# Value projections of four groups per product, in the space of one kept FFN pair

## The chip, the cores and the metric

The kernel runs on all 8 cores of one Trainium2 chip, as one program with different tokens on each core. The time is the device time of the slowest core in microseconds (us). Before the change it is 298.73 us, the median of 3 runs (298.31 to 298.83).

## What is computed

One layer on x of 2 x 512 tokens x 512 features: a half-weighted FFN, attention, and a half-weighted FFN again, in float32.

```
x = x + 0.5 * ffn(layernorm(x))
x = x + attn(layernorm(x))
x = x + 0.5 * ffn(layernorm(x))

ffn(x):  nx = rms_normalised(x) * ln_w
         (silu(nx @ gate.T) * (nx @ up.T)) @ down.T          # inner size 1792
attn(h): qkv = h @ w_qkv       # 32 query heads, 8 key/value groups of 4 query heads, 128 per head
         scores = q @ k.T * scale - slope * sqrt(distance), causal
         softmax(scores) @ v, then @ w_o                      # w_o is 4096 x 512
```

## The kernel before

Four cores share one sequence of 512 tokens. Each core computes the first FFN, the keys and the values for all 512 tokens, and the queries, the attention rows, the output projection and the second FFN for its own 128 tokens. Products keep float32 accuracy by a split: each operand is a high part (rounded to the fast format) and a low part (what is left), and a product is three matmuls, high by high, high by low and low by high (function `three`, L923 to L925).

**Weights.** They come from memory in panels of 512 KB through a ring of five `raw` buffers. The list `STREAM` fixes their order. SyncE loads panel w once the low part of panel w-5 has been made. ScalarE then casts the high part (L484), and GpSimd (POOL) or, for panels in `LOW_ON_DVE`, VectorE (DVE) subtracts it from the raw panel, which gives the low part (L401, L709). Every engine works its own list strictly in order, so a cast that waits for its load holds all that ScalarE has behind it. The split parts lie in fixed places. The first FFN (14 chunks, in 7 pairs) uses two pair buffers; at its end they hold the last two pairs, 5 and 6, and these stay there until the second FFN, which begins with them. Two more pair buffers for the second FFN lie over attention's weights.

**Rounds.** Attention runs in rounds i = -2 to 7. In round i TensorE computes the scores of group i+1 (`score`), turns the probabilities of group i (`turn_probs`, three parts, 0 to 2), projects the queries of group i+2 (`project_q`), adds the output projection of group i-1 (`project_out`), weighs the values of group i (`weigh_values`), turns the queries (`turn_q`), and projects the keys (`project_k`) and a value job (`project_v`) at the round's end. Scores and projections go through PSUM banks: `project_*` and `turn_q` share two banks in turn (`free_bank`: a job may write a bank when the job two before it has been read out). A value job reads out through ScalarE (`v_high`, L531 to L534), then DVE (`v_low`); a key job through ScalarE (`k_first`, `k_hi`, L511 and L512), then DVE (`k_lo`, L732). `score` of a group begins when its `k_lo` is made.

DVE scales the exponentials to probabilities (`scale_probs`, L770), in round 6 for group 7 in three pieces: tile 3, tile 2, then tiles 1 and 0. `turn_probs` needs them. ScalarE reads turned probabilities out as `pt_hi` (L550), DVE as `pt_lo` (L775).

Before the change a value job is half of the keys' tokens by two groups (256 columns): two token blocks of 128, each 4 slices of the depth by three matmuls, 24 matmuls in all. There are eight jobs, one at the end of each round -2 to 5.

Of the kernel before, what the change touches and what calls it, by code (L numbers as in the profile page):

```python
# [113 lines left out]
def macaron_program(nc, x_in, w_gu, w_d, ln_w, w_k, w_v, w_q, w_o, dist_in, out):  # L114
    ctx = ExitStack()
    with ctx:
# [81 lines left out]
        v_hi, v_lo, v_last = [], [], []  # L198
        for n in range(2):
            v_at = cursor[0]  # L200
            v_hi.append(place(f"v_hi{n}", [P, QT - 1, 2 * P], F32R))
            v_lo.append(place(f"v_lo{n}", [P, QT - 1, 2 * P], F32R))
            v_last.append(place(f"v_last{n}", [P, 2 * P], F32))
# [252 lines left out]
        def _(act):  # L456
            def high(panel):
# [68 lines left out]
            def v_high(n):  # L526
                m, late = divmod(n, 2)
                act.wait_ge(v_done, n + 1)
                src = pj_bank[JOB["v", n] % 2]
                if late:  # L530
                    act.copy(v_last[m % 2][:, :], src[:, 2 * P:])  # L531
                    act.copy(v_hi[m % 2][:, 2, :], src[:, 0:2 * P]).then_inc(v_hi_done, 1)
                else:
# [842 lines left out]
```

## Time and profile before

| | before |
|---|---|
| median of 3 runs | 298.73 us |
| the profiled execution: its own time | 298.41 us |
| its span (first to last instruction of the slowest core) | 296.6 us |
| spans of the eight cores | 295.6 to 296.6 us |
| TensorE (PE) busy | 291.5 us, 98% of the span |
| VectorE (DVE), ScalarE (ACT), GpSimd (POOL) busy | 140.5, 163.0, 158.7 us |
| DMA | 41.68 MB, mean 141 GB/s |

Busy time is an engine's time with an instruction in it. Matmuls overlap each other in the pipeline, so that what one costs is read from the starts of its neighbours in the timeline, not from its duration. A row of the timeline gives an instruction's start and its duration; in square brackets stands how long the engine was idle before it and what it waited for.

### The profile page before, as it was taken

To read this page: it belongs to the slowest core of one execution; us is meant where nothing else is said; L and a number is where in the kernel's file an instruction comes from. 1 tells how busy PE (TensorE), PEld (TensorE's weight loads), DVE (VectorE), ACT (ScalarE), POOL (GpSimd) and SP (SyncE) were. 2 spreads that over 40 slices of the span, in tenths; PEclk is the share of its full clock that TensorE was granted. 3 is DMA by queue.
4 is the path that set the end of the run, shared out by engine and by line. 5 is a ranking of instruction groups with operands and counts; after the bars stand their busy time and mean duration, and the time that the engine had idled before them with its cause. 6 is when DMAs were issued, how large, how long until landed. Compare 5 with 4: busy or idle time off the path is not lost.

```text
span 296.6 us, 4116 instructions; the slowest of 8 cores (295.6 to 296.6 us)
## 1 busy us (share of the span) xinstructions
PE 291.5 (98%) x1548; PEld 249.4 (84%) x1548; DVE 140.5 (47%) x283; ACT 163.0 (55%) x321; POOL 158.7 (54%) x89
## 2 busy tenths in 40 slices
PE   8999999999999999999999999999999999999996
PEld 8888888888888888878888888898989898878875
DVE  4775311101111113683456636664565758366663
ACT  2666242233535443245695777747865858686551
POOL 3645715266785852236098097725955174479400
PEclk9999999999999999999999999999999999999999
DMA  6955614233364644003146338460767246257911
GB/s 178 314 183 172 189 65 139 75 98 124 135 197 101 201 141 141 2 0 87 56 129 175 123 105 243 150 212 24 223 180 206 79 147 207 73 152 239 260 59 35
DMA packets 12259, 41.68 MB, mean 141 GB/s; under 512 B 1488, under 2 KB 1744, under 8 KB 12240
## 3 DMA queue, kind: packets, MB, share of 16 engines
q1 hardware_dynamic: 11952, 41.16, 45.5%
q8 instruction: 12, 0.20, 0.3%
q10 hardware_dynamic: 288, 0.26, 0.3%
q14 instruction: 7, 0.06, 0.1%
HBM read 41.16 MB, written 0.26 MB: 140 GB/s over the span
## 4 chain that ended last, share of the span: by engine, by line
PE 87%; DMA 6%; POOL 4%; ACT 1%; DVE 1%; SPq 1%; issue 0%; ACTq 0%
PE bank L923 22%; PE bank L924 22%; PE bank L925 22%; POOL gu_lo L401 3%; DMA raw<-w_gu_dram 3%; PE bank L1092 3%; PE bank L1127 3%; DMA raw<-w_d_dram 2%; PE bank L1128 2%; PE bank L1132 2%; PE bank L1107 1%; PE bank L1115 1%; PE bank L1051 1%; PE bank L946 1%; PE bank L980 1%; PE bank L1109 1%
## 5 line engine op out<-in xcount | busy, mean ns | idle before, releaser
L401 POOL TENSOR_TENSOR gu_lo<-raw,gu_hi 128x1024 fp32r<-128x1024 f32 x18 | 46.1, 2565 | 43.6 <-ACT gu_hi L484 43.6
L401 POOL TENSOR_TENSOR wq_lo<-raw,wq_hi 128x1024 fp32r<-128x1024 f32 x16 | 38.4, 2421 | 37.0 <-ACT wq_hi L484 37.0
L716 DVE TENSOR_TENSOR hf<-bank,silu 128x512 f32<-128x512 f32 x14 | 9.7, 690 | 65.6 <-ACT silu L504 65.6
L923 PE MATMUL bank<-n_hi,gu_hi 128*128 128x512 f32 (+1 forms) x104 | 39.6, 381 | 0.0
L924 PE MATMUL bank<-n_lo,gu_hi 128*128 128x512 f32 (+1 forms) x104 | 39.6, 381 | 0.0
L925 PE MATMUL bank<-n_hi,gu_lo 128*128 128x512 f32 (+1 forms) x104 | 39.6, 381 | 0.0
L504 ACT ACTIVATE silu<-bank 128x512 f32<-128x512 f32 x14 | 8.4, 597 | 47.7 <-PE bank L925 46.9
L923 PE MATMUL bank<-d_hi,h_hi 128*128 128x512 f32 (+1 forms) x72 | 28.3, 393 | 0.0
L925 PE MATMUL bank<-d_hi,h_lo 128*128 128x512 f32 (+1 forms) x72 | 27.7, 384 | 0.0
L924 PE MATMUL bank<-d_lo,h_hi 128*128 128x512 f32 (+1 forms) x72 | 27.6, 384 | 0.0
L484 ACT CAST gu_hi<-raw 128x1024 fp32r<-128x1024 f32 x22 | 22.8, 1051 | 3.6 <-DMA raw<-w_gu_dram 3.6
L925 PEld LDWEIGHTS bank<-n_hi,gu_lo 128*128 128x128 f32 x104 | 19.6, 188 | 3.8
L923 PEld LDWEIGHTS bank<-n_hi,gu_hi 128*128 128x128 f32 x104 | 19.6, 188 | 3.7
L924 PEld LDWEIGHTS bank<-n_lo,gu_hi 128*128 128x128 f32 x104 | 19.6, 188 | 3.6
L541 ACT ACTIVATE scores<-scores,neg_max 128x512 f32<-128x512 f32 (+3 forms) x32 | 17.8, 559 | 6.7 <-DVE neg_max L758 6.7
L758 DVE CUSTOM_DVE_ANT_0 scores<-bank,dist 128x512 f32<-128x512 f32 (+3 forms) x32 | 14.4, 486 | 12.4 <-PE bank L925 12.4
L775 DVE TENSOR_TENSOR pt_lo<-bank,pt_hi 128x512 fp32r<-128x512 f32 (+2 forms) x24 | 13.2, 554 | 13.5 <-ACT pt_hi L550 13.3
L770 DVE TENSOR_SCALAR scores<-scores,row_inv 128x512 f32<-128x512 f32 (+3 forms) x32 | 19.3, 661 | 0.4
L923 PE MATMUL bank<-wv_hi,n_hi 128*128 128x256 f32 x64 | 18.1, 284 | 0.0
L924 PE MATMUL bank<-wv_lo,n_hi 128*128 128x256 f32 x64 | 18.1, 283 | 0.0
L925 PE MATMUL bank<-wv_hi,n_lo 128*128 128x256 f32 x64 | 18.1, 283 | 0.0
L401 POOL TENSOR_TENSOR wo_lo<-raw,wo_hi 128x1024 fp32r<-128x1024 f32 x7 | 16.9, 2412 | 0.0
(187 smaller groups left out, 745.8 us busy)
## 6 DMA issues: line engine op xcount, KB each, us to landing
raw<-w_gu_dram SPq DMA_DIRECT2D x23, 512.0 KB, 4.3
raw<-w_q_dram SPq DMA_DIRECT2D x16, 512.0 KB, 4.4
raw<-w_o_dram SPq DMA_DIRECT2D x16, 512.0 KB, 4.6
raw<-w_d_dram SPq DMA_DIRECT2D x12, 512.0 KB, 5.1
raw<-w_k_dram SPq DMA_DIRECT2D x4, 512.0 KB, 4.5
raw<-w_v_dram SPq DMA_DIRECT2D x4, 512.0 KB, 3.7
raw<-w_gu_dram SPq DMA_DIRECT2D x2, 256.0 KB, 5.1
x_others<-x_dram SPq DMA_DIRECT2D x2, 256.0 KB, 7.8
```

The lines of the kernel that those rows point to most:

```text
L401: pool.tensor_tensor(lo, raw[w % RING][:, :], f(hi), ALU.subtract).then_inc(low_pool_done, 1)
L484: act.copy(panel_parts(panel)[0], raw[w % RING][:, :]).then_inc(high_done, 1)
L541: act.activation(s, s, ACT.Exp, bias=neg_max[:, g % 2, t:t + 1], scale=-1.0, accum_out=row_sum[:, g % 2, t:t + 1]).then_inc(exp_done, 1)
L716: dve.tensor_tensor(hf[c % 2][:, :], ffn_u[c % 2][:, :], silu[c % 2][:, :], ALU.mult).then_inc(h_done, 1)
L758: dve.tensor_tensor_reduce(scores[g % 2][:, SCORE_AT[t]:SCORE_AT[t + 1]], s_bank[u % 2][:, 0:w], dist[:, SEQ - w:SEQ], SCALE * 2.0 ** -g, ...
L770: dve.tensor_scalar(s, s, row_inv[:, g % 2, t:t + 1], None, ALU.mult).then_inc(probs_ready, 1)
L775: dve.tensor_tensor(pt_lo[g % 2][:, part], pt_bank[(3 * g + n) % 2][:, 0:PT_AT[n + 1] - PT_AT[n]], f(pt_hi[g % 2][:, part]), ALU.subtract) ...
L923: pe.matmul(dst, w_hi, m_hi, start=first, stop=False)
L924: pe.matmul(dst, w_hi, m_lo, start=False, stop=False)
L925: return pe.matmul(dst, w_lo, m_hi, start=False, stop=last)
L1092: ins = pe.transpose(dst[:, at * P:(at + 1) * P], scores[g % 2][:, SCORE_AT[t] + j * P:SCORE_AT[t] + (j + 1) * P], ident[:, :])
L1127: pe.matmul(y_bank[:, :], flat(o_hi[g % 2], h), w_hi[:, h, :], start=False, stop=False, skip_group_check=True)
```

## The change

A value job now takes one token block of 128 by four groups (512 columns): 4 slices by three matmuls, 12 in all. There are again eight jobs, four for each half ("quad") of the groups. Job 0 stands in round -2, jobs 1, 2 and 3 in round -1, and jobs 4 to 7 in rounds 0 to 3; rounds 4 and 5 have none. The weights of a quad take 8 KB per partition for each part instead of 4 KB. They lie where pair 5 of the FFN was kept (`gu_hi1`, `gu_lo1`), and the values of the first quad partly in that pair's `d_hi1` and `d_lo1`. So pair 5 is loaded and split anew: `gu2 1 0` at the end of round 4, `gu2 1 1` and `d2 1` at the end of round 5. The second FFN begins with pair 6. Four value panels of 512 KB are loaded, as before.

```diff
-for step, panel in zip(range(6, 13), [("k", 0), ("q", 0, 0), ("q", 0, 1), ("v", 0), ("o", 0, 0), ("o", 0, 1)]):
+for step, panel in zip([6, 7, 8, 9, 10, 12, 13], [("k", 0), ("q", 0, 0), ("q", 0, 1), ("o", 0, 0), ("o", 0, 1), ("v", 0), ("v", 1)]):
+QUAD = NG // 2
+VALUE_JOBS = {-2: [0], -1: [2, 3], 0: [4], 1: [5], 2: [6], 3: [7]}
...
-    values = [("v", g // 2)] if g % 2 == 0 and g < NG else []
+    values = {-1: [("v", 2), ("v", 3)], 4: [("gu2", 1, 0)], 5: [("gu2", 1, 1), ("d2", 1)]}.get(i, [])
...
-PAIRS2 = [NPAIR - 2, NPAIR - 1] + list(range(NPAIR - 2))
-HELD2 = [(NPAIR - 2) % 2, (NPAIR - 1) % 2]
-BUFFER2 = [(HELD2 + [2, 3])[s % 4] for s in range(NPAIR)]
+PAIRS2 = [NPAIR - 1] + list(range(NPAIR - 1))
+BUFFER2 = [s % 4 for s in range(NPAIR)]
...
+        jobs += [("q", g)] + ([("v", 1)] if g == 1 else []) + [("qt", g), ("k", g)] + [("v", n) for n in VALUE_JOBS.get(g - 2, [])]
...
+        wv_hi = place("wv_hi", [P, KT, QUAD * P], F32R, cursor[0] - 3 * wv_bytes)
+        wv_lo = place("wv_lo", [P, KT, QUAD * P], F32R, cursor[0] - wv_bytes)
...
+                elif kind == "v":
+                    act.wait_ge(*((gu_done, NC - 2) if n < 2 else (v_done, QT)))
+                elif kind == "gu2" and n == 1:
+                    act.wait_ge(v_done, NG)
+                elif kind == "d2" and n == 1:
+                    act.wait_ge(pv_done, QUAD)
...
             def project_v(n):
-                for b in range(2):
-                    tokens = slice((2 * late + b) * P, (2 * late + b + 1) * P)
-                    for k in range(KT):
-                        ins = three(dst[:, 2 * P * b:2 * P * (b + 1)], n_hi[:, k, tokens], n_lo[:, k, tokens],
-                                    wv_hi[:, k, :], wv_lo[:, k, :], k == 0, k == KT - 1)
+                quad, b = divmod(n, QT)
+                tokens = slice(b * P, (b + 1) * P)
+                for k in range(KT):
+                    if k % 2 == 0:
+                        ready(("v", 2 * quad + k // 2))
+                    ins = three(dst[:, :], n_hi[:, k, tokens], n_lo[:, k, tokens], wv_hi[:, k, :], wv_lo[:, k, :], k == 0,
+                                k == KT - 1)
...
+                if i == -1:
+                    project_v(1)
                 if -2 < i < NG - 2:
                     turn_q(i + 2)
                 if i + 2 < NG:
                     project_k(i + 2)
-                    project_v(i + 2)
+                for n in VALUE_JOBS.get(i, []):
+                    project_v(n)
```

Three places show what this moves. In the rows, names carry buffer numbers, and the square brackets the semaphores that an instruction waits for. Lines 923, 924, 925, 1051 and 1077 of the kernel before are 930, 931, 932, 1061 and 1087 of the changed one.

TensorE at the end of round 5, before: the last key matmul of group 7, the value job, and the first scores of round 6.

```order
L925 MATMUL bank0<-n_hi_63,wk_lo_87 128x512
L923 MATMUL bank1<-wv_hi_82,n_hi_63 128x256 [waits q_lo_done,low_pool_done]
L924 MATMUL bank1<-wv_lo_83,n_hi_63 128x256
L925 MATMUL bank1<-wv_hi_82,n_lo_64 128x256
...
L923 MATMUL bank2<-k_hi_100,q_hi_115 128x512 [waits biased,q_lo_done,k_lo_done]
L924 MATMUL bank2<-k_lo_101,q_hi_115 128x512
L925 MATMUL bank2<-k_hi_100,q_lo_116 128x512
```

The same place now:

```order
L930 MATMUL bank1<-n_hi_63,wk_hi_86 128x512
L931 MATMUL bank1<-n_lo_64,wk_hi_86 128x512
L932 MATMUL bank1<-n_hi_63,wk_lo_87 128x512
L930 MATMUL bank2<-k_hi_100,q_hi_115 128x512 [waits biased,q_lo_done,k_lo_done]
L931 MATMUL bank2<-k_lo_101,q_hi_115 128x512
L932 MATMUL bank2<-k_hi_100,q_lo_116 128x512
```

The 24 value matmuls between the keys and the scores that wait for `k_lo_done` are gone. The end of round 4 looks the same.

TensorE in round -1, before: the last scores (L1077), the turned queries (L1051) and the keys of group 1.

```order
L1077 MATMUL bank3<-k_first_102,q_first_114 128x128 [waits biased]
L1051 MATMUL bank1<-ident_49,q_rows_113 128x128 [waits q_rows_done,v_lo_done]
L1051 MATMUL bank1<-ident_49,q_rows_113 128x128 [waits q_rows_done]
L923 MATMUL bank0<-n_hi_63,wk_hi_86 128x512 [waits q_rows_done,low_pool_done]
L924 MATMUL bank0<-n_lo_64,wk_hi_86 128x512
```

The same place now:

```order
L1087 MATMUL bank3<-k_first_102,q_first_114 128x128 [waits biased]
L930 MATMUL bank1<-wv_hi_76,n_hi_63 128x512 [waits low_pool_done,v_lo_done]
...
L932 MATMUL bank1<-wv_hi_76,n_lo_64 128x512
L1061 MATMUL bank0<-ident_49,q_rows_113 128x128 [waits q_rows_done]
L930 MATMUL bank1<-n_hi_63,wk_hi_86 128x512 [waits v_lo_done,low_pool_done]
L931 MATMUL bank1<-n_lo_64,wk_hi_86 128x512
```

Value job 1 now writes bank 1, and the keys of group 1 follow in the same bank with only `turn_q` between; they wait for the `v_lo` of that job. Before, `turn_q` had the bank of value job 0, and the keys that of the queries.

ScalarE from the end of round 5 into round 6, before: the keys' and values' read-out, one weight cast, and then the probabilities.

```order
L511 ACTIVATE k_first_102<-bank0 128x128 [waits k_done]
L512 ACTIVATE k_hi_100<-bank0 128x512
L531 COPY v_last1_110<-bank1 128x256 [waits v_done]
L532 CAST v_hi1_108<-bank1 128x256
L484 CAST wo_hi_over_n_96<-raw4_71 128x1024 [waits raw_in4,v_done,k_done]
L550 CAST pt_hi0_119<-bank4 128x512 [waits pt_done]
```

The same place now:

```order
L523 ACTIVATE k_first_102<-bank1 128x128 [waits k_done]
L524 ACTIVATE k_hi_100<-bank1 128x512
L496 CAST gu_hi1_73<-raw0_67 128x1024 [waits raw_in0,v_done]
L496 CAST d_hi1_80<-raw1_68 128x1024 [waits raw_in1,pv_done]
L496 CAST wo_hi_over_n_96<-raw2_69 128x1024 [waits raw_in2,v_done,k_done]
L558 CAST pt_hi0_119<-bank4 128x512 [waits pt_done]
```

Two casts of the pair that is loaded anew stand ahead of the one that was there; POOL makes the three low parts in the same order.

## Rows read from the trace of the kernel before

**Rows 1.** Busy time by stretch, rounds 0 to 5: PE, PEld, DVE, ACT, POOL, clock, DMA.

```profile
140.00:230.00 90.00, 90.00 (x539) 79.54 (x538) 51.46 (x123) 63.24 (x145) 54.35 (x22) 1.00 0.51 152
```

**Rows 2.** The page's costliest groups: count, busy us, mean ns, idle before.

```profile
L923 PE MATMUL bank<-wv_hi,n_hi 128*128 128x256 f32 x64 | 18.1, 284 | 0.0
L484 ACT CAST gu_hi<-raw 128x1024 fp32r<-128x1024 f32 x22 | 22.8, 1051 | 3.6 <-DMA raw<-w_gu_dram 3.6
```

**Rows 3.** Timeline of rounds -2 and -1: start us, duration us, engine, line.

```profile
135.37 0.28 PE L923 MATMUL bank<-wv_hi,n_hi 128*128 128x256 f32 x1
138.12 0.28 PE L925 MATMUL bank<-wv_hi,n_lo 128*128 128x256 f32 x1
138.24 0.40 PE L923 MATMUL bank<-k_hi,q_hi 128*128 128x512 f32 x1
138.44 0.59 ACT L534 CAST v_hi<-bank 128x512 fp32r<-128x512 f32 x1 [2.10 <-PE bank L925]
139.46 0.39 PE L923 MATMUL bank<-wq_hi,own_hi 128*128 128x512 f32 x1
142.22 0.28 PE L923 MATMUL bank<-k_hi,q_hi 128*128 128x256 f32 x1
142.94 0.63 PE L1051 MATMUL bank<-ident,q_rows 128*128 128x128 f32 x4
143.32 0.47 PE L923 MATMUL bank<-n_hi,wk_hi 128*128 128x512 f32 x1
```

**Rows 4.** Timeline of the end of round 5.

```profile
241.03 0.39 PE L925 MATMUL bank<-n_hi,wk_lo 128*128 128x512 f32 x1
241.25 0.28 PE L923 MATMUL bank<-wv_hi,n_hi 128*128 128x256 f32 x1
241.63 0.59 ACT L512 ACTIVATE k_hi<-bank 128x512 fp32r<-128x512 f32 x1
242.25 0.69 DVE L732 SCALAR_TENSOR_TENSOR k_lo<-bank,k_hi 128x512 fp32r<-128x512 f32 x1 [2.20 <-ACT k_hi L512]
242.86 1.28 DVE L709 TENSOR_TENSOR wo_lo<-raw,wo_hi 128x1024 fp32r<-128x1024 f32 x1
```

**Rows 5.** Timeline of the start of round 0.

```profile
149.04 0.40 PE L923 MATMUL bank<-k_hi,q_hi 128*128 128x512 f32 x1
151.03 0.42 DVE L747 TENSOR_TENSOR v_lo<-bank,v_hi 128x256 fp32r<-128x256 f32 x1
151.52 0.48 PE L923 MATMUL bank<-wq_hi,own_hi 128*128 128x512 f32 x1
```

**Rows 6.** Timeline: POOL and DVE at work together, rounds 1 and 6.

```profile
177.85 1.42 DVE L709 TENSOR_TENSOR wo_lo<-raw,wo_hi 128x1024 fp32r<-128x1024 f32 x1
178.22 3.31 POOL L401 TENSOR_TENSOR wk_lo<-raw,wk_hi 128x1024 fp32r<-128x1024 f32 x1
246.00 2.41 POOL L401 TENSOR_TENSOR wo_lo_over_n<-raw,wo_hi_over_n 128x1024 fp32r<-128x1024 f32 x1 [2.94 <-ACT wo_hi_over_n L484]
247.51 1.18 DVE L770 TENSOR_SCALAR scores<-scores,row_inv 128x512 f32<-128x512 f32 x1
```

**Rows 7.** Timeline of rounds 5 and 6.

```profile
235.93 4.77 POOL L401 TENSOR_TENSOR wo_lo_over_q<-raw,wo_hi_over_q 128x1024 fp32r<-128x1024 f32 x2 [9.13 <-ACT wo_hi_over_q L484]
245.98 0.59 ACT L550 CAST pt_hi<-bank 128x512 fp32r<-128x512 f32 x1
249.82 0.42 DVE L770 TENSOR_SCALAR scores<-scores,row_inv 128x384 f32<-128x384 f32 x1
250.75 0.55 DVE L770 TENSOR_SCALAR scores<-scores,row_inv 128x256 f32<-128x256 f32 x2
251.53 2.39 POOL L401 TENSOR_TENSOR wo_lo_over_n<-raw,wo_hi_over_n 128x1024 fp32r<-128x1024 f32 x1 [3.12 <-ACT wo_hi_over_n L484]
251.62 0.93 PE L1092 MATMUL bank<-ident,scores 128*128 128x128 f32 x7
```

**Rows 8.** All loads into the ring, from issue to landing.

```profile
DMA to landing us min/median/max: 3.2/4.5/11.0
```

More of the change, by code:

```diff
@@ L103, in job_list @@
 def job_list():
-    jobs = [("q", 0), ("qt", 0), ("k", 0), ("v", 0), ("q", 1), ("qt", 1), ("k", 1), ("v", 1)]
-    for g in range(2, NG):
-        jobs += [("q", g), ("qt", g), ("k", g), ("v", g)]
+    jobs = []
+    for g in range(NG):
+        jobs += [("q", g)] + ([("v", 1)] if g == 1 else []) + [("qt", g), ("k", g)] + [("v", n) for n in VALUE_JOBS.get(g - 2, [])]
     return {job: n for n, job in enumerate(jobs)}, jobs
@@ L160, in macaron_program @@
         gu_lo = [place(f"gu_lo{n}", [P, 2, 2, KT, P], F32R) for n in range(2)]
-        d_hi = [place(f"d_hi{n}", [P, 2, D], F32R) for n in range(2)]
-        d_lo = [place(f"d_lo{n}", [P, 2, D], F32R) for n in range(2)]
+        wv_bytes = 4 * KT * QUAD * P
+        wv_hi = place("wv_hi", [P, KT, QUAD * P], F32R, cursor[0] - 3 * wv_bytes)
+        wv_lo = place("wv_lo", [P, KT, QUAD * P], F32R, cursor[0] - wv_bytes)
+        d_hi, d_lo, d_at = [], [], []
+        for n in range(2):
+            d_at.append(cursor[0])
+            d_hi.append(place(f"d_hi{n}", [P, 2, D], F32R))
+            d_lo.append(place(f"d_lo{n}", [P, 2, D], F32R))
         wq_at = cursor[0]
@@ L168, in macaron_program @@
         wq_lo = place("wq_lo", [P, KT, GH * P], F32R)
-        wv_hi = place("wv_hi", [P, KT, 2 * P], F32R)
-        wv_lo = place("wv_lo", [P, KT, 2 * P], F32R)
+        past_wq_at = cursor[0]
+        cursor[0] += 4 * 4 * D
         third_at = cursor[0]
@@ L196, in macaron_program @@
         xc = [place(f"xc{n}", [P, D], F32, xc_at + 4 * D * n) for n in range(2)]
[L198 to L203, printed above, removed]
+        v_at, v_bytes = cursor[0], 4 * (QT - 1) * QUAD * P
+        v_hi = [place("v_hi0", [P, QT - 1, QUAD * P], F32R, d_at[1]), place("v_hi1", [P, QT - 1, QUAD * P], F32R)]
+        v_lo = [place("v_lo0", [P, QT - 1, QUAD * P], F32R, past_wq_at), place("v_lo1", [P, QT - 1, QUAD * P], F32R)]
+        v_last = [place("v_last0", [P, QUAD * P], F32, d_at[1] + v_bytes), place("v_last1", [P, QUAD * P], F32)]
         xn = [place(f"xn{n}", [P, D], F32, v_at + 4 * D * n) for n in range(2)]
@@ L526, in v_high @@
             def v_high(n):
-                m, late = divmod(n, 2)
+                quad, b = divmod(n, QT)
                 act.wait_ge(v_done, n + 1)
[L529 to L533, printed above, removed]
-                    act.copy(v_hi[m % 2][:, 0:2, :], src[:, :]).then_inc(v_hi_done, 1)
+                dst = v_hi[quad][:, b, :] if b < QT - 1 else v_last[quad][:, :]
+                act.copy(dst, pj_bank[JOB["v", n] % 2][:, :]).then_inc(v_hi_done, 1)
             def exp(g, t):
@@ L623, in _ @@
                 if i == -1:
+                    v_high(1)
                     q_high(1)
@@ L742, in v_low @@
             def v_low(n):
[L743 removed]
+                quad, b = divmod(n, QT)
+                if b == QT - 1:
+                    return
                 dve.wait_ge(v_hi_done, n + 1)
[L745 to L751 removed]
+                dve.tensor_tensor(v_lo[quad][:, b, :], pj_bank[JOB["v", n] % 2][:, :], f(v_hi[quad][:, b, :]),
+                                  ALU.subtract).then_inc(v_lo_done, 1)
             def bias_max(g, t):
@@ L848, in _ @@
                     bias_max(i + 1, 2)
-                if i + 1 < NG:
-                    v_low(i + 1)
+                for n in VALUE_JOBS.get(i - 1, []):
+                    v_low(n)
                 if i >= 0:
@@ L1110, in weigh_values @@
                     if j == QT - 2:
-                        pe.matmul(o_bank[:, (QT - 1) * P:], v_last[m % 2][:, head], pt_last[g % 2][:, :], start=False,
+                        pe.matmul(o_bank[:, (QT - 1) * P:], v_last[quad][:, head], pt_last[g % 2][:, :], start=False,
                                   stop=False)
@@ L1243, in _ @@
                     project_k(i + 2)
-                    project_v(i + 2)
+                for n in VALUE_JOBS.get(i, []):
+                    project_v(n)
             project_out(NG - 1)
```

41 lines of the change are left out of this document (18 added, 23 removed).

## The prediction

> **What bounds the kernel now.** I read the busy times by stretch first, then the timeline of TensorE where the change cuts, and then, for each wait that the changed order creates, the timeline of the engines that end it. In rounds 0 to 5 TensorE is busy for 90.00 of 90.00 us at the full clock of 1.00, while DVE, ACT and POOL are busy 51, 63 and 54 us [rows 1]. TensorE is the bound, and nothing it needs comes late. So a change pays what it takes from TensorE's own row of matmuls, and costs every wait that it uncovers there. The three other engines are half idle on average; that says nothing about a single place, and it is single places that count here.
>
> **Term 1, the value products.** There are 64 x 3 = 192 matmuls of 256 columns [rows 2]. One job of 24 runs from 135.37 to 138.24, 2.87 us; 12 matmuls of 512 columns, those of a query projection, run from 139.46 to 142.22, 2.76 us [rows 3]. The changed job is 12 matmuls of 512 columns, so it saves 0.11 us, and eight save 0.88 us. Bounds: nothing (if the new job took 2.87), and 0.88 us from these rows, which I take, since the new matmul has the query projection's shape. The Trainium skill, page "TensorE: Matmul & The Clock Gate", section "Back-to-back issue gap", puts the gap of a matmul at its columns over the clock plus 2.5 ns; by that 24 and 12 matmuls would lie some 30 ns apart per job and all eight would save about 0.24 us, an estimate from that page. The rows say 0.88, and the sum goes by the rows.
>
> **Term 2, keys before scores.** In rounds 4 and 5 the value job stood between the key projection and the scores, which wait for the keys' low part. It now stands earlier, so it is neither saved nor paid twice, but its cover is gone. At the end of round 5 the last key matmul starts at 241.03, and the next product could start at 241.25. ScalarE's `k_hi` starts at 241.63 and takes 0.59; DVE's `k_lo` starts at 242.25 and takes 0.69, so it ends at 242.94 [rows 4]. TensorE waits 242.94 - 241.25 = 1.69 us. Until now 2.87 us of value matmuls hid that. It comes twice, at the ends of rounds 4 and 5: 3.38 us. Nothing else is left to hide it, because scores are the next instruction in order.
>
> **Term 3, value job 1 before the keys in round -1.** The keys of group 1 now need the bank that value job 1 has just filled. Read-out starts 0.32 us after the start of a last 256-column matmul (138.12 to 138.44), which lasted 0.28, and so 0.43 after that of a 512-column one, which lasts 0.39. Then come the cast, 0.59 [rows 3], the 0.03 between the two engines, and DVE's 0.69 for a bank [rows 4]: 1.74 us from the last matmul's start. TensorE has 0.22 of that matmul's turn and 0.38 of `turn_q` (142.94 to 143.32) [rows 3] to fill it. It waits 1.74 - 0.60 = 1.14 us.
>
> **Term 4, the query bank in round 0.** `project_q` of group 2 now follows value job 2 in its bank. That job's `v_lo` can begin at 151.03 as before, but with 512 columns it takes 0.69 instead of 0.42 and ends at 151.72; TensorE wants the bank at 151.52 [rows 5]. 0.20 us.
>
> **Term 5, POOL and DVE in round 6.** The pair that is loaded anew costs three loads of 512 KB, three casts of 1.05 us [rows 2] and three splits on POOL of about 2.4 us. On average there is room. The first, at the end of round 4, falls where DVE scales nothing and ScalarE would wait, and costs nothing; without that cover it is 1.05 us. The other two are queued just ahead of round 6, whose chain runs over DVE's scaling. And DVE's scaling and POOL's splits exclude each other. POOL's split from 246.00 ends at 248.41; DVE's scaling that starts inside it, at 247.51, ends at 248.69, 0.28 later. The other way round, DVE's split ends at 177.85 + 1.42 = 179.27, and POOL's, begun at 178.22, takes 3.31 and ends at 181.53, 2.26 after it [rows 6]. So whoever comes second waits for the other's whole instruction. The Trainium skill says the same, page "SBUF — State Buffer", section "Who interferes with whom": DVE's two-port operations and GpSimd share one port pair, an exclusive lock that the first to start holds for its instruction. By that rule the trace agrees; a bandwidth share would give only a fraction of this term.
>
> Followed through, on the clock of the trace with round 5 in place: the casts of `gu2 1 1`, `d2 1` and `o 6 0` run back to back from 242.22 to about 245.2, if the last load is there. Its ring slot comes free when POOL's two splits from 235.93 end, at 240.70 [rows 7], and with 3.2 to 4.5 us to land [rows 8] it is there at 243.9 to 245.2. So `pt_hi` of group 6 begins at about 245.1. The scaling of tile 3 begins 1.53 us after `pt_hi` (245.98 to 247.51 [rows 6, 7]), so at 246.6. POOL's split of `gu2 1 1` is held by DVE's split until 242.86 + 1.28 = 244.14 [rows 4], and ends at about 246.5; `d2 1` then runs to 248.9. Tile 3 misses the gap by 0.1 us, waits, and ends at 249.2. Tile 2 comes 1.13 us later (248.69 to 249.82), at 250.3, into POOL's split of `o 6 0`, 249.2 to 251.6, and ends at 251.85. Tiles 1 and 0 come 0.51 later (250.24 to 250.75), at 252.35. The split of `o 6 1` starts 2.84 after tile 3 (248.69 to 251.53), at 252.0, ahead of them by 0.35, and ends at 254.4; with 0.55 for two tiles they end at 254.95. Today they end at 251.30, 0.23 before that split begins and 0.32 before TensorE starts the transposes that need them, at 251.62; the fourth of these, which takes tile 0, stands at about 251.95 [rows 7]. Without this term TensorE would be there at 251.95 - 2.87 + 1.69 = 250.77. With it, at about 255.0: 4.2 us. Bounds: nothing, if no scaling meets a split, and 4.2 if all three do. I take 4.2, as the meeting shown in rows 6 is complete.
>
> **Edits priced at nothing.** The value panels move to steps 12 and 13 of the first FFN; their splits there are covered by the down products. The second FFN starts with pair 6, whose order and loads stay. Rounds 1 to 3 only shift. The casts of value panels 2 and 3 come ahead of `pt_hi` of group 0; that chain has a few tenths of a microsecond to spare in round 0, which the range holds.
>
> **Sum.** -0.88 + 3.38 + 1.14 + 0.20 + 4.2 = +8.0 us on the profiled execution's 298.41 gives 306.4. The median shown is 298.73, 0.32 above that execution, so 306.5 is my forecast. Semaphore times of a few hundredths each are left out.
>
> **Rivals.** (a) Tile 3 misses its gap, but tiles 1 and 0 win their 0.35 us race and end at 252.9: term 5 is 252.85 - 250.77 = 2.1, the time 304.4. For it: the lead rests on four added steps. Against: all come from one engine's fixed order. (b) Tile 3 wins its 0.1 us race at 246.5. Tile 2 then meets the next split, and the last two tiles one more: term 5 is 1.5 to 3.6, the time 303.8 to 305.9. For it: the margin is the smallest here. Against: DVE has to come earlier than the rows have it. (c) The lock costs nothing, because the splits fall elsewhere: term 5 goes, 302.3. Against it: POOL has some 10 us of splits for about 8 us of round. (d) Faster: the waits of terms 2 and 3 stay hidden, and term 1 is left, 297.9. The place is the scores after `project_k`. It decides from the point at which the keys' read-out ends within about 0.2 us of their last matmul's slot; the rows have 1.69. (e) The clock drops in the new waits to the lower of its two levels, 1.2 of 2.4 GHz. Rows 1 show 1.00, but TensorE never waits there, so this trace can't exclude it. As half speed doubles the time, 5 us of matmuls at that level add 5 us: about 311.
>
> **Chances.** Forecast 44 in 100, with its own range 305.6 to 307.4; (a) 22; (b) 13; (c) 10; (d) 5; (e) 4; within 0.2% 2, which needs most of terms 2, 3 and 5 to be wrong together. A measurement can tell about 0.2% (0.6 us) from no change. Faster 0.05, same 0.02, slower 0.93. The range is 302.0 to 307.8: it takes in (a), (b) and (c) and leaves out (d), (e) and a late landing, for which rows 8 have a maximum of 11.0.
>
> **What would show it.** Term 1: 512-column value matmuls 0.23 us apart. Term 2: TensorE idle for about 1.7 us before the first scores of rounds 5 and 6, ended by `k_lo`. Term 3: about 1.1 us idle before the keys in round -1, ended by `v_lo`. Term 5: scalings of 1 to 2.5 us in round 6, each ending 0.2 to 0.6 us after a POOL split, and TensorE idle before the transposes of group 7. The prediction is wrong if TensorE stays busy through the ends of rounds 4 and 5, or if the scalings of round 6 run at 0.3 to 0.5 us while the time still rises.

## The result, and the profile after

The changed kernel takes 307.64 us (median of 4 runs, 306.98 to 308.89), the kernel before 298.52 us beside it (4 runs). The ratio is 1.0304, with a 95% interval of 1.0274 to 1.0334: slower by 9.1 us. Forecast were 306.5 us, in a range of 302.0 to 307.8. The profiled execution took 307.65 us with a span of 305.5 us; the spans of its cores are 303.2 to 305.5 us. Executions in which the cores of a die ran longer at a lower mean granted clock are left out of all medians and ratios.

To see where the 9 us lie, I cut each core's time at matmuls that both kernels have: the first of the key projections, then the first 512-column score matmul of each group 0 to 7, then the first of the six matmuls that keep TensorE warm behind round 7. The lengths are differences of starts in the timeline, as medians over the eight cores, in us.

| stretch | before | after | difference |
|---|---|---|---|
| first keys to scores of group 0 (value job 0) | 5.71 | 5.54 | -0.17 |
| scores 0 to 1 (round -1; one value job, now three) | 10.80 | 17.23 | +6.43 |
| scores 1 to 2 (round 0) | 13.81 | 13.64 | -0.17 |
| each of the three behind it (rounds 1 to 3) | 16.25 | 16.08 | -0.17 |
| scores 5 to 6 (round 4; one value job, now none) | 16.25 | 15.10 | -1.15 |
| scores 6 to 7 (round 5; the same) | 16.25 | 15.27 | -0.98 |
| scores 7 to the warm matmuls (rounds 6 and 7) | 16.11 | 21.41 (19.82 to 22.52) | +5.30 |
| from there to the end of the last matmul | 33.22 | 33.26 | +0.04 |

They add up to 8.8 us. All are the same on all cores to 0.1 us, except the last two: rounds 6 and 7 of the changed kernel differ as the brackets say, and the last stretch is up to 0.6 us longer on single cores of both kernels. The waits of TensorE in the changed kernel, on its slowest core (the page of waits: instruction that waited, what it waited for, us in total, times, longest):

```profile
PE bank L930 <- DVE k_lo L741: 3.2, 2, 1.6
PE bank L1102 <- DVE scores L776: 1.7, 1, 1.7
PE bank L1126 <- DVE pt_lo L781: 1.1, 1, 1.1
...
PE bank L930 <- DVE v_lo L756: 1.1, 1, 1.1
```

None of these four stands in the kernel before, where TensorE was busy for all of the 90 us from 140 to 230 us [rows 1]. The timeline at the places that the prediction names (rounds -2 to 0, and the end of round 5):

```profile
135.09 0.39 PE L930 MATMUL bank<-wv_hi,n_hi 128*128 128x512 f32 x1
137.81 0.39 PE L930 MATMUL bank<-k_hi,q_hi 128*128 128x512 f32 x1
...
144.87 0.40 PE L932 MATMUL bank<-wv_hi,n_lo 128*128 128x512 f32 x1
145.31 0.58 ACT L542 CAST v_hi<-bank 128x512 fp32r<-128x512 f32 x1 [1.53 <-PE bank L932]
145.93 0.69 DVE L756 TENSOR_TENSOR v_lo<-bank,v_hi 128x512 fp32r<-128x512 f32 x1 [2.96 <-ACT v_hi L542]
146.76 0.47 PE L930 MATMUL bank<-n_hi,wk_hi 128*128 128x512 f32 x1 [1.05 <-DVE v_lo L756]
...
157.00 0.69 DVE L756 TENSOR_TENSOR v_lo<-bank,v_hi 128x512 fp32r<-128x512 f32 x1
157.74 0.50 PE L930 MATMUL bank<-wq_hi,own_hi 128*128 128x512 f32 x1
...
244.90 2.36 POOL L409 TENSOR_TENSOR wo_lo<-raw,wo_hi 128x1024 fp32r<-128x1024 f32 x1
245.27 0.39 PE L932 MATMUL bank<-n_hi,wk_lo 128*128 128x512 f32 x1
245.87 0.59 ACT L524 ACTIVATE k_hi<-bank 128x512 fp32r<-128x512 f32 x1
246.50 0.69 DVE L741 SCALAR_TENSOR_TENSOR k_lo<-bank,k_hi 128x512 fp32r<-128x512 f32 x1 [2.19 <-ACT k_hi L524]
247.24 0.50 PE L930 MATMUL bank<-k_hi,q_hi 128*128 128x512 f32 x1 [1.58 <-DVE k_lo L741]
```

The first two rows hold value job 0: 2.72 us for 12 matmuls, where 24 took 2.87 [rows 3]. The others are the waits of terms 3, 4 and 2: each reads a bank out through ScalarE, then VectorE, and TensorE has nothing else to do. (The POOL row is for later.) Round 6, with POOL, VectorE's scaling of group 7 and TensorE:

```profile
247.47 3.12 POOL L409 TENSOR_TENSOR gu_lo<-raw,gu_hi 128x1024 fp32r<-128x1024 f32 x1 [0.22 <-ACT gu_hi L496]
248.26 0.68 DVE L764 CUSTOM_DVE_ANT_0 scores<-bank,dist 128x512 f32<-128x512 f32 x1
250.53 2.42 POOL L409 TENSOR_TENSOR d_lo<-raw,d_hi 128x1024 fp32r<-128x1024 f32 x1
251.75 1.49 DVE L776 TENSOR_SCALAR scores<-scores,row_inv 128x512 f32<-128x512 f32 x1
252.88 2.60 POOL L409 TENSOR_TENSOR wo_lo_over_n<-raw,wo_hi_over_n 128x1024 fp32r<-128x1024 f32 x1
254.36 1.33 DVE L776 TENSOR_SCALAR scores<-scores,row_inv 128x384 f32<-128x384 f32 x1
256.08 0.39 PE L1126 MATMUL bank<-pt_lo,v_hi 128*128 128x256 f32 x1 [1.12 <-DVE pt_lo L781]
256.08 2.35 POOL L409 TENSOR_TENSOR wo_lo_over_n<-raw,wo_hi_over_n 128x1024 fp32r<-128x1024 f32 x1 [0.60 <-ACT wo_hi_over_n L496]
256.14 2.63 DVE L776 TENSOR_SCALAR scores<-scores,row_inv 128x256 f32<-128x256 f32 x2
258.63 1.33 PE L1102 MATMUL bank<-ident,scores 128*128 128x128 f32 x5 [1.71 <-DVE scores L776]
```

Each scaling ends 0.2 to 0.35 us behind a POOL split that ran when it began: 253.24 behind 252.95, 255.69 behind 255.48, and the two tiles of the third at 258.77 behind 258.43. Before, they took 1.18, 0.42 and 0.55 us [rows 6, 7]. TensorE waits 1.12 us for `pt_lo`, which stands behind tile 2 on VectorE, and 1.71 us for tile 1. What comes then was not in the sum. The same stretch in windows (us; PE, PEld, DVE, ACT, POOL busy with counts; granted clock; DMA share; GB/s), on the slowest core:

```profile
255.00:257.50 2.50, 0.83 (x4) 0.52 (x4) 2.46 (x4) 1.58 (x3) 1.90 (x2) 1.00 0.66 216
257.50:260.00 2.50, 1.37 (x6) 1.36 (x7) 1.90 (x4) 0.59 (x2) 0.93 (x1) 0.57 0.62 180
260.00:262.50 2.50, 2.50 (x7) 1.81 (x7) 1.13 (x2) 0.48 (x1) 0.00 (x0) 0.50 0.56 223
262.50:265.00 2.50, 2.50 (x12) 2.31 (x11) 0.42 (x1) 0.54 (x2) 0.00 (x0) 0.56 0.02 7
```

From the second wait on the granted clock is at 0.50, the lower of its two levels (1.2 of 2.4 GHz), for some 7 us. It fell on seven of the eight cores of this execution, on five for 3.4 us and on two for 6.8 us; on core 1 it stayed at 1.00 in this stretch, and that core needs 19.82 us from the scores of group 7 to the warm matmuls, the slowest 22.52. It is not the same in every run: a mean granted clock of 0.994 or less over the whole span stands at 7, 5, 6 and 5 of the eight cores in the four runs.

### The profile page after: what moved, and what is told of

The parts are those of the page before. It is cut to its first block, busy times and chain, and to the rows that moved or that the text cites. A ratio compares the mean times of both kernels' runs of the same rounds, so it can differ in the third digit from the quotient of the medians.

```text
span 305.5 us, 3940 instructions; the slowest of 8 cores (303.2 to 305.5 us)
## 1 busy us (share of the span) xinstructions
PE 293.5 (96%) x1452; PEld 246.4 (81%) x1452; DVE 141.8 (46%) x281; ACT 165.7 (54%) x320; POOL 167.2 (55%) x92
## 4 chain that ended last, share of the span: by engine, by line
PE 86%; DVE 4%; DMA 4%; ACT 4%; POOL 2%; issue 0%; ACTq 0%
PE bank L930 22%; PE bank L932 22%; PE bank L931 22%; PE bank L1102 3%; DMA lnw_col<-ln_w_dram 2%; PE bank L1139 2%; PE bank L1138 2%; PE bank L1143 2%; DVE scores L776 2%; POOL wo_lo_over_q L409 2%; PE bank L987 2%; DMA raw<-w_o_dram 1%; PE bank L1118 1%; PE bank L1126 1%; ACT n_hi L505 1%; PE bank L1061 1%
## 5 line engine op out<-in xcount | busy, mean ns | idle before, releaser
L409 POOL TENSOR_TENSOR gu_lo<-raw,gu_hi 128x1024 fp32r<-128x1024 f32 x20 | 52.4, 2625 | 49.1 <-ACT gu_hi L496 49.1
L496 ACT CAST gu_hi<-raw 128x1024 fp32r<-128x1024 f32 x24 | 25.0, 1052 | 3.1 <-DMA raw<-w_gu_dram 3.0
L776 DVE TENSOR_SCALAR scores<-scores,row_inv 128x512 f32<-128x512 f32 (+3 forms) x32 | 22.1, 749 | 0.4
L409 POOL TENSOR_TENSOR d_lo<-raw,d_hi 128x1024 fp32r<-128x1024 f32 x7 | 16.8, 2398 | 3.4 <-ACT d_hi L496 3.4
L496 ACT CAST wq_hi<-raw 128x1024 fp32r<-128x1024 f32 x16 | 16.2, 1065 | 0.0
L558 ACT CAST pt_hi<-bank 128x512 fp32r<-128x512 f32 (+2 forms) x24 | 11.4, 474 | 8.1 <-PE bank L1102 8.0
```

Source lines behind the costliest of these rows:

```text
L409: pool.tensor_tensor(lo, raw[w % RING][:, :], f(hi), ALU.subtract).then_inc(low_pool_done, 1)
L496: act.copy(panel_parts(panel)[0], raw[w % RING][:, :]).then_inc(high_done, 1)
L558: act.copy(pt_hi[g % 2][:, PT_AT[n]:PT_AT[n + 1]], src[:, 0:w]).then_inc(pt_hi_done, 1)
L776: dve.tensor_scalar(s, s, row_inv[:, g % 2, t:t + 1], None, ALU.mult).then_inc(probs_ready, 1)
```

## The experiments

All have five rounds. Runs of one group share their runs of the kernel before, whose medians lie between 298.37 and 299.54 us, so ratios are compared. The stretches are those of the table above, medians over the eight cores. "Round 6 on" is the stretch from the scores of group 7 to the warm matmuls. Stretches come from the one profiled execution, so that "round 6 on" also depends on how many cores' clocks fell in it.

| kernel | us | ratio (95%) | round -1 | round 4 | round 5 | round 6 on |
|---|---|---|---|---|---|---|
| before | | 1 | 10.80 | 16.25 | 16.25 | 16.11 |
| changed | 307.64 | 1.0304 (1.0274 to 1.0334) | 17.23 | 15.10 | 15.27 | 21.41 |
| e1_reload_early | 303.65 | 1.0135 (1.0115 to 1.0155) | 17.22 | 15.10 | 15.26 | 16.21 |
| e2_keys_first | 307.21 | 1.0266 (1.0240 to 1.0293) | 17.21 | 13.40 | 15.30 | 21.72 |
| e3_v1_after_keys | 307.66 | 1.0280 (1.0259 to 1.0302) | 16.06 | 15.10 | 15.26 | 19.80 |
| e4_fill | 305.82 | 1.0263 (1.0241 to 1.0284) | 17.21 | 15.10 | 15.23 | 19.87 |
| e5_no_split | 304.76 | 1.0186 (1.0159 to 1.0213) | 17.22 | 15.10 | 15.26 | 16.63 |
| e6_all | 300.97 | 1.0090 (1.0078 to 1.0103) | 16.06 | 14.38 | 15.24 | 16.80 |
| e7_all_halves | 302.26 | 1.0139 (1.0123 to 1.0154) | 16.56 | 14.41 | 15.29 | 16.80 |
| e8_late_split | 305.42 | 1.0257 (1.0226 to 1.0289) | 17.23 | 13.40 | 13.47 | 21.86 |
| e9_all_covered | 300.40 | 1.0042 (1.0022 to 1.0062) | 16.07 | 14.39 | 14.24 | 16.34 |
| e10_level | 299.12 | 1.0001 (0.9985 to 1.0017) | 16.06 | 14.07 | 14.53 | 15.56 |
| e11_ahead | 302.23 | 1.0094 (1.0054 to 1.0134) | 16.06 | 13.40 | 16.93 | 16.72 |
| e12_down_late | 298.63 | 0.9997 (0.9984 to 1.0011) | 16.06 | 13.40 | 14.47 | 15.57 |

**Term 5 and the pair that is loaded anew.** Two kernels take it apart: one loads the pair earlier, one keeps loads and casts and leaves out POOL's splits of the pair in round 6 (all but 8 of 1024 columns), so that its output lacks that pair's low parts.

```diff
-    values = {..., 4: [("gu2", 1, 0)], 5: [("gu2", 1, 1), ("d2", 1)]}
+    values = {..., 3: [("d2", 1)], 4: [("gu2", 1, 0), ("gu2", 1, 1)]}     # e1_reload_early
...
+                if panel in (("gu2", 1, 1), ("d2", 1)):                    # e5_no_split
+                    pool.tensor_tensor(lo[0:8 columns], raw[0:8 columns], hi[0:8 columns], ALU.subtract)
```

> The changed kernel, with the pair that is loaded anew coming one to two rounds earlier: its down panel at the end of round 3, both gate-and-up panels at the end of round 4, none in round 5. Theory (the two splits of the pair in round 6 hold VectorE's scaling of group 7, and TensorE's wait there lets its clock fall): the scalings of group 7 take 0.3 to 1.2 us again, the wait before the transposes of group 7 goes, the granted clock of round 6 stays at 1.00 on all cores, and the time falls from 307.6 by the 3.7 us of round 6 and by 1 to 2.6 us of clock, to 301.3 to 302.9 us. Rival 1 (round 6 is late because its scores start late, the pair is innocent): 306 to 308. Rival 2 (the splits only move the harm to rounds 4 and 5): 304 to 306, with waits on the scalings in round 5.

> The changed kernel, with POOL's splits of gu2 1 1 and d2 1 cut from 1024 columns to 8; loads and casts stay. The second FFN uses the high parts of pair 5 in place of its low parts, in as many matmuls. Theory (VectorE's scaling waits for whole POOL splits): the wait before the transposes of group 7 falls from 1.7 to at most 0.3 us and that for pt_lo from 1.1 to at most 0.2, with the clock at 1.00; 302.5 to 303.8 us. Rival (what delays round 6 is ScalarE, whose two more casts and one late load push pt_hi of group 6 back by 1.1 us): the waits stay above 1.5 us in all, 305 to 307 us.

e1: round 6 on takes 16.17 to 16.26 us on all eight cores, the clock keeps 1.00 there, and 5.0 us go (1.69% of 298.5). The timeline of its round 6, core 0:

```profile
247.14 3.10 POOL L409 TENSOR_TENSOR wo_lo_over_n<-raw,wo_hi_over_n 128x1024 fp32r<-128x1024 f32 x1 [0.26 <-ACT wo_hi_over_n L496]
250.40 0.49 DVE L776 TENSOR_SCALAR scores<-scores,row_inv 128x512 f32<-128x512 f32 x1
252.38 0.42 DVE L776 TENSOR_SCALAR scores<-scores,row_inv 128x384 f32<-128x384 f32 x1
253.31 0.55 DVE L776 TENSOR_SCALAR scores<-scores,row_inv 128x256 f32<-128x256 f32 x2
254.10 2.39 POOL L409 TENSOR_TENSOR wo_lo_over_n<-raw,wo_hi_over_n 128x1024 fp32r<-128x1024 f32 x1 [3.86 <-ACT wo_hi_over_n L496]
```

All scalings lie between two splits and take their own 0.42 to 0.55 us. e5: three cores reach 16.2 us and two more 16.6 to 16.7, with both casts still on ScalarE, so that the splits, not the casts, are what cost. The clock keeps 1.00 in this stretch, and no core waits for a scaling ahead of the transposes any more. By its ratio the kernel stands at 304.1 us, a little above what was expected, since on the other three cores (17.4 to 18.8) something else is late. On the slowest, core 3:

```profile
251.37 1.05 ACT L500 CAST wo_hi_over_n<-raw 128x1024 fp32r<-128x1024 f32 x1 [2.87 <-DMA raw<-w_o_dram]
252.32 0.58 ACT L562 CAST pt_hi<-bank 128x512 fp32r<-128x512 f32 x1
```

There the load of `o 6 0` lands late, and `pt_hi` stands behind its cast; on the other two ScalarE waits 1.90 and 1.44 us for the same load. It shows on some cores only, at 1 to 2.6 us. e1, which has the panels elsewhere, has none of it, so it is likely a second cost of the pair, through the ring of loads; no run changes the loads alone. The lock is the larger part on most cores.

**The clock.**

```diff
+                    if g == NG - 2 and j == QT - 2:  fill(4)      # weigh_values, ahead of the wait for pt_lo
+                    if g == NG - 1 and n == 0 and t == 1:  fill(7)  # turn_probs, ahead of the wait for tile 1
```

> The changed kernel, with matmuls that nothing reads in TensorE's two waits of round 6: 4 of 512 columns ahead of the wait for the last pt_lo of group 6, 7 ahead of the wait for tile 1 of group 7. Theory (the clock falls because TensorE stands still there): the granted clock of round 6 stays at 1.00 on all eight cores, the stretch from the scores of group 7 to the first matmul kept warm takes 19.7 to 20.0 us everywhere, as on the one core of the changed kernel whose clock held, and not 21.2 to 22.5; 7.0 to 8.0 us over the kernel before (the changed kernel is 9.1 over it). Rival (the clock falls for another reason, such as the load of the engines together): 21 to 22.5 us on most cores, 9 to 9.5 over.

The clock stays at 1.00 on all eight cores in this stretch, and it takes 19.8 to 19.9 us on seven of them, as on core 1 of the changed kernel; on core 3 it takes 21.0 at full clock, since a load lands late (ScalarE waits 2.53 us for `o 6 0`). The windows of its slowest core that answer to those above:

```profile
257.50:260.00 2.50, 2.38 (x12) 1.60 (x11) 2.50 (x3) 0.59 (x1) 2.11 (x1) 1.00 0.77 205
260.00:262.50 2.50, 2.50 (x16) 2.14 (x16) 1.71 (x3) 1.05 (x3) 0.00 (x0) 1.00 0.68 213
```

The scalings come as late as before, only TensorE works through the time. Over the four runs of e4 a mean granted clock of 0.994 or less stands at one core of 32, where the changed kernel has 23 of 32. So it is TensorE's standing still that lets the clock fall there, and the fall costs up to 2.7 us more on a core (22.52 against 19.82). The ratio is 0.4% better, about 1.2 us, but the intervals overlap; the granted clock and the stretches show the effect, not the time.

**Term 3.**

```diff
-VALUE_JOBS = {-2: [0], -1: [2, 3], ...}        # and project_v(1) ahead of turn_q(1)
+VALUE_JOBS = {-2: [0], -1: [1, 2, 3], ...}     # behind project_k(1)
```

> The changed kernel, with value job 1 behind the keys of group 1 in round -1 instead of ahead of turn_q, so that the keys take the bank of the queries and each value job has another job between itself and the next user of its bank. Theory: the 1.05 us wait on v_lo goes, with the 0.2 us of restart around it, and nothing else changes: 307.6 - 1.2 = 306.4 us. Rival (the wait moves on to the next user of the bank, value job 3 or the queries of group 2): 307.4 to 307.8.

Round -1 falls from 17.23 to 16.06 us on every core: the wait and its restart (the second matmul behind it starts 0.31 us after the first, not 0.23), 1.17 us, go, and no other stretch takes them. The time does not show it (1.0280 against 1.0304, intervals overlap). Part of that is the first FFN: the first keys of the profiled run's slowest core come at 136.01 us where the other seven have 131.2 to 133.3. The stretch decides here, not the time. (The 19.80 us of round 6 are no gain of this edit: TensorE's waits there are as long as in the changed kernel, but in this execution the clock fell there on two cores only. In the three other runs 6, 7 and 7 cores show a mean of 0.994 or less.)

**Term 2.**

```diff
-                if i >= 0:
+                if i >= 0 and i not in (4, 5):
                     weigh_values(i)
...
                     project_k(i + 2)
+                if i in (4, 5):
+                    weigh_values(i)
```

> The changed kernel, with weigh_values moved behind turn_q and project_k in rounds 4 and 5 (read-outs in the same order), so that 1.80 us of matmuls stand where TensorE waits 1.58 us for k_lo, twice. Theory (terms add up, the two waits are worth 1.74 us each): both waits go, 307.6 - 3.5 = 304.1 us. Rival 1 (the wait of round 6 is set by the splits and casts at fixed places, so that it grows by what round 5 gains): 305.9. Rival 2 (the later read-out of the weighed values holds the output projection or the scaling): no gain, 307 to 308.

Round 4 falls by 1.70 us to 13.40, as the theory has it, and round 5 keeps its 15.3. The wait for `k_lo` is gone there too; a new one stands at its start (timeline, core 3):

```profile
230.57 2.39 POOL L410 TENSOR_TENSOR wo_lo<-raw,wo_hi 128x1024 fp32r<-128x1024 f32 x1
230.85 3.18 DVE L723 TENSOR_TENSOR wo_lo<-raw,wo_hi 128x1024 fp32r<-128x1024 f32 x1
233.96 0.68 DVE L769 CUSTOM_DVE_ANT_0 scores<-bank,dist 128x512 f32<-128x512 f32 x1
234.70 0.39 PE L937 MATMUL bank<-k_hi,q_hi 128*128 128x256 f32 x1 [1.46 <-DVE neg_max L769]
```

VectorE's split of `o 4 1` begins 0.28 us after POOL's and waits for it: 3.18 us instead of 1.2. The bias behind it, and the scores that need it, come late. Neither the theory nor a rival had this place. And round 6 gives most of the gain of round 4 back, as rival 1 has it: on the four cores whose clock holds it takes 21.01 us, not 19.82. Counted from the first keys, the scores of group 7 start 1.7 us earlier than in the changed kernel, but TensorE gets past its wait for tile 1 only 0.5 us earlier. The next kernel tests the meeting of the two splits by VectorE's split alone:

```diff
+                if i == 5:
+                    low(("o", 4, 1))      # behind bias_max(6, 0), no longer at the end of round 4
```

> e2_keys_first with VectorE's split of the panel o 4 1 taken from the end of round 4 and put behind the bias of the last tile in round 5. In e2_keys_first the stretch from the scores of group 6 to those of group 7 kept its 15.3 us: that split, 3.18 us long, lay against one of POOL from 230.57 to 232.96, and held the bias, and TensorE waited 1.46 us for that. Theory (it is the lock at a new place): this stretch falls from 15.3 to 13.5 to 13.9 us, 1.4 to 1.8 us under e2_keys_first. Rival (what holds the stretch is the later start of the bias through the order of the read-outs): 15.0 to 15.3 us.

Round 5 falls to 13.47 us: the lock it was. With terms 1 and 2 alone, 16.25 - 2.87 = 13.38 is what such a round needs, so the waits for `k_lo` were worth 1.7 and 1.9 us. The time follows little (1.0257 against 1.0266), as round 6 stays at 21 to 24 us: on the three cores whose clock holds it takes 21.0 to 21.6.

**All together, and term 1 by itself.**

```diff
+                if i in (5, 6):
+                    turn_probs(i, 0)
+                    turn_probs(i, 1)
+                    score_high_first(i + 1)   # k_hi x q_hi and k_hi x q_lo of tiles 3 and 2, then those with k_lo
```

> All waits mended at once: value job 1 behind the keys (as in e3_v1_after_keys), the pair loaded earlier (as in e1_reload_early), and in rounds 5 and 6 two steps that take the place of the lost cover: the first two turned parts of the probabilities go ahead of the scores, and the scores of tiles 3 and 2 begin with the four products that need only k_hi, those with k_lo behind them. Theory: the waits ahead of the scores shrink from 1.58 to at most 0.3 us, all other waits of the changed kernel go, and what is left is the 0.15 to 0.17 us that each of eight value jobs saves: 1.0 us under the kernel before, ratio 0.996 to 0.998. Rival 1 (round 6 begins earlier against POOL's splits, VectorE's scaling is held): 0 to 1.5 us over it. Rival 2 (the scores come no earlier by it): 2 us over.

> e6_all with each value product of 512 columns cut into two of 256, so that a value job has 24 matmuls again; everything else stands. Theory (the only gain of the change is the width of the matmuls, 0.15 to 0.17 us for each job): 1.2 to 1.3 us over e6_all, level with the kernel before. Rival (the gain of e6_all over the kernel before, if any, comes from its new order): no difference to e6_all.

e6 misses its expectation by 3.6 us. The turned probabilities cover the wait for the keys, but until now they covered the read-out of the scores (core 7):

```profile
232.88 0.38 PE L930 MATMUL bank<-k_hi,q_hi 128*128 128x256 f32 x1 [1.16 <-DVE neg_max L763]
```

It is 1.16 us in round 5 and 0.97 in round 6: a cover was moved, not made. e7 differs from e6 only in the width of the value products. It takes 302.26 against 300.97 us, and by stretches 0.17 (job 0) + 0.50 (three jobs in round -1) + 0.15 + 3 x 0.17 = 1.33 us. So eight jobs save 1.3 us, which is the whole of what the change has to give.

**Can it be kept?** Four kernels try. e9 covers the scores' read-out with projections:

> e6_all with a new cover for the wait that it created. There the turned probabilities no longer stood between the scores of tiles 2 and 1, and TensorE waited 1.16 and 0.97 us for the bias of tile 3. Here the first half of the query projection (round 5) and the first half of the output projection (round 6) stand in that place, 1.4 us each. Theory (the read-out of the scores is the wait, and any 1.2 us of other matmuls hide it): the stretch from the scores of group 6 to those of group 7 falls from 15.2 to 13.5 to 13.8 us, that behind it from 16.8 to 15.2 to 15.7, 2.2 to 3.2 us under e6_all's 1.0090 of the kernel before, so a ratio of 0.996 to 1.001. Rival (VectorE's splits and scalings, held by POOL's, set the pace of these two rounds whatever TensorE does): no less than 14.8 and 16.5 us, ratio over 1.006.

It gains 1.0 and 0.5 us in the two rounds, less than expected: 0.4% slower than before. The profile lists no wait of TensorE there any more, but the starts still show 0.4 to 0.5 us of delay in each round ahead of the third part of the turned probabilities.

> The mends that worked, put together: value job 1 behind the keys; the pair loaded earlier (down panel at the end of round 3, first gate-and-up panel in the middle of round 4, second at its end); in round 4 the weighed values behind the keys with the split of o 4 1 put off, as in e8_late_split; at the start of round 6 the two turned parts ahead of the scores, the scores with k_hi first, and half of the output projection ahead of the scores of tiles 1 and 0. Theory (each wait is worth what its stretch showed, and the lock does not come back elsewhere): the stretches of rounds 4, 5 and 6 take 13.4, 14.4 and 15.9 to 16.3 us, all stretches 0.1 to 0.6 us less than before, ratio 0.998 to 1.000. Rival (the splits of POOL and VectorE, moved together, meet in round 5): 15 us or more there, ratio over 1.003.

e10 is level with the kernel before. Round 4 missed by 0.67 us. The timeline of VectorE and POOL there, core 0:

```profile
223.65 5.90 DVE L780 TENSOR_SCALAR scores<-scores,row_inv 128x512 f32<-128x512 f32 x4
...
229.94 0.68 DVE L745 SCALAR_TENSOR_TENSOR k_lo<-bank,k_hi 128x512 fp32r<-128x512 f32 x1
```

```profile
221.72 2.40 POOL L410 TENSOR_TENSOR gu_lo<-raw,gu_hi 128x1024 fp32r<-128x1024 f32 x1 [0.32 <-ACT gu_hi L497]
224.65 4.82 POOL L410 TENSOR_TENSOR wq_lo<-raw,wq_hi 128x1024 fp32r<-128x1024 f32 x2 [0.53 <-ACT wq_hi L497]
```

Again scalings lie against splits, and `k_lo` stands behind them: the four take 5.90 us, where they take 1.28 us if no split gets ahead of any of them (from 175.42 us on the same core) and 3.47 us if one does (from 191.49).

> e10_level with the three panels of the pair placed anew: first gate-and-up panel at the end of round 3, the second and the down panel at the end of round 4. In e10_level POOL split a panel of the pair until 224.12, so that only one of the four scalings of group 5 (223.65 to 229.55) came ahead of POOL's next two splits; q_lo and k_lo stood behind them, and TensorE waited 0.51 us for k_lo. Theory (the lock again: with POOL free at that place most of the scalings run before its splits): that wait goes, the stretch from the scores of group 5 to those of group 6 falls from 14.07 to 13.4 us as in e8_late_split, the others stay, ratio 0.996 to 0.999. Rival (the down panel at the end of round 4 takes the gain back, by ScalarE's cast ahead of the probabilities of group 5 or POOL's split against VectorE's late one): the stretch behind it grows from 14.5 to 15 us or more, ratio 0.9995 or over.

Round 4 goes to 13.40, and round 5 to 16.93: with one panel more ahead of them the loads of `o 5 0` and `o 5 1` come late, and `k_hi` waits behind their casts (core 0).

```profile
244.75 1.04 ACT L497 CAST wo_hi<-raw 128x1024 fp32r<-128x1024 f32 x1 [1.42 <-DMA raw<-w_o_dram]
...
245.87 0.59 ACT L525 ACTIVATE k_hi<-bank 128x512 fp32r<-128x512 f32 x1
246.51 0.50 PE L1105 MATMUL bank<-k_hi,q_hi 128*128 128x512 f32 x1 [1.86 <-ACT k_hi L525]
```

The window behind that wait (columns as above):

```profile
248.00:251.00 3.00, 3.00 (x10) 2.42 (x9) 2.96 (x9) 2.09 (x6) 2.55 (x1) 0.50 0.85 292
```

Here one single wait is enough for the clock: it fell behind these 1.86 us, and on core 4 behind 1.96 us, for 3.4 us each. On the six other cores, where no single wait at this place is above 1.20 us, it stayed at 1.00.

> e11_ahead with the pair's down panel moved from the end of round 4 to round 7, ahead of the last output read-out: the second FFN needs it late. In e11_ahead the stretch of round 4 fell to 13.40 us as expected, but round 5 rose to 15.6 to 17.1: with one panel more in front of them the loads of o 5 0 and o 5 1 waited for the ring, ScalarE's casts waited for those loads, and k_hi stood behind the casts (1.9 us of wait on TensorE). Theory: without that panel round 5 takes 14.4 to 14.6 us again and round 6 15.4 to 15.7, as in e10_level, and round 4 stays at 13.4; all stretches some 0.7 us less than before, ratio 0.996 to 0.999. Rival (the late split of o 4 1 keeps the ring late by itself): round 5 at 15 us or more, ratio over 1.002.

By stretches e12 stands where the theory put it, at 126.91 us from the first keys to the warm matmuls against 127.69 before. The time does not confirm a gain: 298.63 against 298.92 us, ratio 0.9997, interval 0.9984 to 1.0011. It is level with the kernel before; that it is 0.8 us better is shown for those stretches only.

## Why the prediction came out as it did, step by step

The mechanisms were there, but that the total fell into the range is in part luck: some sizes missed, and what they left open was filled by a fall of the clock that the sum put at nothing. The sum's last step is also written wrong: 306.4 + 0.32 is 306.7, not 306.5.

- **Term 1** was mis-sized: -0.88 forecast, -1.3 measured (e7 against e6). The price came from the query projection, 2.76 us for 12 matmuls; the value products lie 0.227 us apart and take 2.72, and the restart at a job's end is shorter too. By the formula that the Trainium skill, page "TensorE: Matmul & The Clock Gate", section "Back-to-back issue gap", has for an isolated matmul (columns over the clock plus 2.5 ns) it would be 0.24 us, an estimate: the trace does not agree. Two matmuls of 256 columns cost 2 x 2.87 / 24 = 0.239 us [rows 3], one of 512 costs 2.72 / 12 = 0.227, so each matmul saved is worth some 12 ns, and the restarts at the ends of jobs the rest.
- **Term 2**, 1.69 us twice: right. Idle time 1.58 us each; whole cost by stretches 1.7 and 1.9.
- **Term 3**, 1.14 us: right. Idle 1.05 us; e3 takes 1.17 away.
- **Term 4**, 0.20 us: right at its place, and worth nothing in the sum. The query projection starts 2.71 us after the scores (157.74 - 155.03) where it was 2.48 [rows 5], 0.23 later. But round 0 as a whole loses the same 0.17 us as rounds 1 to 3, in which this wait doesn't come; in round 0 of before a delay of about the same size stood ahead of the value job, whose first matmul starts 0.38 us after the last one of the keys (159.53 to 159.91) and not 0.23, as in round 1. The step missed that.
- **Term 5**, 4.2 us: the mechanism right, the size 0.5 too large: 19.82 - 16.11 = 3.7 us at full clock. The three scalings end 6.0, 8.45 and 11.5 us after the first score of group 7; the working has 6.25, 8.9 and 12.0 (249.2, 251.85 and 254.95, less 242.95). The order of the meetings is as forecast: tile 3 misses its gap, by 0.15 to 0.33 us on the four cores whose load of `o 6 0` is there in time or nearly so, by more on the others (forecast 0.1); tiles 1 and 0 lose their race. They lose it by 0.06 us (256.08 to 256.14), not 0.35, and by 0.05 to 0.08 on six other cores, so rival (a) was a near thing; on core 5 VectorE starts 0.03 us ahead and its two tiles take 2.73 us all the same. On five cores ScalarE waits 0.2 to 1.75 us for that load, yet on all eight TensorE gets past tile 1 at 11.4 to 11.6 us behind the score: the row of splits sets the pace. That whole instructions wait for each other is shown by e1, e5 and e8. By the rule of the Trainium skill on the shared ports (page "SBUF — State Buffer", section "Who interferes with whom") the trace agrees, at two more places than I had looked at.
- **Rival (e), the clock**, stood at 4 in 100 and outside the sum, and it came, though not in the waits of 1.58 us ahead of the scores, and at less than the 5 us of its price: it fell in round 6 around the two waits on scalings and costs up to 2.7 us on a core. This is the step that failed: the waits of term 5 were priced at full clock. It fills what terms 1 and 5 and the net of term 4 left: -1.3 + 3.6 + 1.2 + 3.7 = 7.2 us at full clock, and the median core has 1.6 us of clock on it (21.41 - 19.82). Without it the kernel would be at about 306, with it it is at 307.6, beside the forecast's own range of 305.6 to 307.4.
- **Rivals (b), (c) and (d)** are out: tile 3 won its race on no core, the lock costs 3.7 us, and no wait of terms 2 and 3 stayed hidden.

## What to carry to other kernels

Work that looks worth thinning out may be the cover of a read-out: ask of each block that is moved what was being read out beneath it, and price that first. Here 1.3 us of matmul issue were saved and 4.8 us of read-outs laid bare, and each cover borrowed from elsewhere (the weighed values, the turned probabilities) uncovered the next. Where two engines exclude each other, an added split is not priced by its engine's average load but by what it meets: list every long instruction of both engines over the round and see which pairs touch. And a mend is judged by its stretch on all cores, since the time of the slowest of eight can hide a microsecond: the 1.17 us of e3 stand in every core's stretch and not in the time.

## What the runs showed of the hardware that I had not expected

- TensorE's clock stayed at 1.00 behind the single waits of 1.05 and 1.58 us on all cores of the changed kernel. In its round 6 it fell to 0.50, for 3.4 or 6.8 us, on the seven cores with a wait of 0.4 to 1.4 us and one of 1.7 to 1.8 us some 0.8 us apart; on core 1, with 0.68 and 1.70 us, it stayed. With matmuls in those two waits it did not fall on any. Two waits are not needed: one of 1.86 or 1.96 us did it on two cores of e11. Nor are they always enough: with the same two waits it fell on two cores of eight in the profiled execution of e3. What decides between those cores no run here shows.
- Not every instruction of VectorE waits for POOL. The bias (248.26, 0.68 us, in the round 6 rows) ran at its usual length inside a POOL split, and so did `k_lo` at 246.50, 0.69 us, inside one from 244.90 to 247.26. Both read a PSUM bank. The ones that were held, scalings and splits, read and write SBUF only. In these traces a held split took up to 3.18 us instead of 1.2, and four held scalings 5.90 us instead of 1.28.
